# The norms of the stream on GpSimd in pieces, and the spread of the inverse sums on ScalarE

**Profile.** One profiled execution on the slowest core, in us unless ns is written; L12 is line 12 of the kernel. 1 busy time (PEld: TensorE's weight loads), 2 busy tenths in 40 slices (PEclk: granted clock), 3 DMA queues, 4 the chain that ended last, 5 costly groups with the idle time before them and its releaser, 6 DMA issues.

```text
span 2073.6 us, 42402 instructions
## 1 busy us (share of the span) xinstructions
PE 1862.0 (90%) x13166; PEld 1595.3 (77%) x13166; DVE 1393.3 (67%) x3687; ACT 1250.6 (60%) x3399; POOL 745.6 (36%) x1062
## 2 busy tenths in 40 slices
PE   6887777877879999989999997899999989999978
PEld 5655455655769998878999985789899878988967
DVE  5876688987456666666666666566666666666664
ACT  5866687988246656646666553266666556666631
POOL 4423445345134333333333332143333333333330
PEclk8988898998999999999999998999999999999989
DMA  6212032350011000100010001000100001001000
GB/s 180 57 47 61 16 79 49 85 149 1 1 59 42 21 20 29 32 21 21 21 41 20 20 26 44 17 22 21 41 20 20 27 23 35 21 20 40 6 1 21
DMA packets 65300, 76.70 MB, mean 37 GB/s; under 512 B 6777, under 2 KB 52089, under 8 KB 65146
## 3 DMA queue, kind: packets, MB, share of 16 engines
q1 hardware_dynamic: 64458, 74.09, 12.5%
q10 hardware_dynamic: 688, 0.73, 0.1%
HBM read 48.58 MB, written 1.05 MB: 24 GB/s over the span
## 4 chain that ended last, share of the span: by engine, by line
PE 59%; DVE 5%; ACT 4%; issue 3%; DVEq 0%; POOL 0%; ACTq 0%
PE PS L1596 17%; PE PS L1612 9%; PE PS L1625 9%; PE PS L1534 8%; PE PS L1509 7%; PE PS L1523 4%; PE PS L1230 2%; PE PS L1582 1%; DVE vr_lo L1907 1%; ACT hf L1247 1%; ACT vr_hi L1705 1%; DVE gb_lo L1271 1%; DVE nmaxb L1939 1%; PE PS L1630 1%; DVE pT_lo L1918 0%
## 5 line engine op out<-in xcount | busy, mean ns | idle before, releaser
L1727 ACT ACTIVATE shared<-PS,nmaxb 128x257 f32<-128x257 f32 x512 | 238.8, 473 | 78.4 <-DVE nmaxb L1939 78.1
L845 ACT ACTIVATE W<-W,nmax 128x256 f32<-128x256 f32 x512 | 254.9, 503 | 26.2 <-DVE nmax L1138 25.9
L1819 POOL TENSOR_TENSOR shared<-shared,rsb 128x512 f32<-128x512 f32 x256 | 267.0, 1043 | 0.0
L1817 POOL TENSOR_TENSOR p_key<-shared,rsb 128x2 f32 (+1 forms) x256 | 49.7, 194 | 556.0 <-DVE rsb L1944 556.0
L1713 ACT ACTIVATE pT_hi<-PS 128x512 fp32r<-128x512 f32 x256 | 153.3, 599 | 159.3 <-PE PS L1523 158.1
L769 PE MATMUL PS<-ident,W 128*128 128x128 f32 x1024 | 179.8, 305 | 69.7 <-ACT W L845 31.3
L769 PEld LDWEIGHTS PS<-ident,W 128*128 128x128 f32 x1024 | 122.0, 153 | 117.7 <-issue 51.4
L1918 DVE TENSOR_TENSOR pT_lo<-PS,pT_hi 128x512 fp32r<-128x512 f32 x256 | 175.0, 684 | 23.0 <-ACT pT_hi L1713 23.0
L1939 DVE TENSOR_REDUCE nmaxb<-PS 128x2 f32<-128x514 f32 x256 | 175.6, 686 | 6.8 <-PE PS L1509 6.7
L1612 PE MATMUL PS<-pT_hi,vr_hi 128*128 128x256 f32 x512 | 156.3, 305 | 12.7 <-DVE vr_lo L1907 9.7
L1625 PE MATMUL PS<-wo_h,oT_hi 128*128 128x256 f32 x512 | 154.1, 301 | 13.2 <-DVE hf L1887 13.2
(11 more groups left out here) (259 smaller groups left out, 5930.0 us busy)
## 6 DMA issues: line engine op xcount, KB each, us to landing
k_st<-k_hl SPq DMA_DIRECT2D x96, 128.0 KB, 2.7
q_st<-q_hl SPq DMA_DIRECT2D x96, 128.0 KB, 2.6
stage_k<-in_wk SPq DMA_DIRECT2D x32, 256.0 KB, 3.5
stage_v<-in_wv SPq DMA_DIRECT2D x32, 256.0 KB, 4.4
stage_q<-in_wq SPq DMA_DIRECT2D x32, 256.0 KB, 4.1
stage_o<-in_wo SPq DMA_DIRECT2D x32, 256.0 KB, 2.7
mst<-in_w SPq DMA_DIRECT2D x4, 1024.0 KB, 6.4
mws<-in_s_w SPq DMA_DIRECT2D x2, 1024.0 KB, 6.2
```

The lines of the kernel that those rows point to most:

```text
L845: e = nc.scalar.activation(W[:, i % 6, qt * S:(qt + 1) * S], W[:, i % 6, qt * S:(qt + 1) * S], ACT.Exp, bias=nmax[:, i % 4, qt:qt + 1], sc ...
L1727: e = nc.scalar.activation(pb[:, sl, qt, 0:S + 1], PS[:, 2 * (s % 2) + qt, 0:S + 1], ACT.Exp, bias=nmaxb[:, sl, qt:qt + 1], accum_out=sumb ...
L1819: nc.gpsimd.tensor_tensor(pb[:, sl, :, 0:S], pb[:, sl, :, 0:S], rsb[:, sl, :].unsqueeze(2).to_broadcast([P, 2, S]), ALU.mult).then_inc(nor ...
```

**Timings so far.**

| | before |
|---|---|
| median of 3 runs | 2074.53 us |
| time of the profiled execution | 2075.54 us |
| span in the profile | 2073.6 us |
| TensorE busy | 1862.0 us (90%) |
| VectorE busy | 1393.3 us (67%) |
| ScalarE busy | 1250.6 us (60%) |
| GpSimd busy | 745.6 us (36%) |
| granted TensorE clock, mean | 0.957 |

**Computes.**

```python
# stage 0: 32 heads of 8 (8 key/value heads), norm after the residual sum
q = x @ Wq + bq;  k = ctx @ Wk + bk;  v = ctx @ Wv + bv
attn = softmax(q k^T / sqrt(8) + mask)
x = attn v @ Wo + bo + x
x = (x - mean) * rsqrt(var + 1e-6) * gamma + beta

# stages 1 and 2: 16 heads of 16; 1 is self-attention, 2 looks at ctx
h = layernorm(x, ln1_s, ln1_b)            # eps 1e-5
x = x + attention(h, h, h, mask) @ w_ao + b_ao
h = layernorm(x, ln2_s, ln2_b)
x = x + attention(h, ctx, ctx, mask) @ w_co + b_co

# MLP of the same layer
h = layernorm(x, ln3_s, ln3_b)
x = x + gelu(h @ w1 + b1) @ w2 + b2
# then two layers more: cross-attention with 16 heads of 128, twice, and an MLP
```

**Modification.** The spread of the inverse sums moves from GpSimd (step e+3 after the last unit e of the half block) to ScalarE (step e+4). The norm, which GpSimd issued whole in one step, becomes 7 pieces (stage 0's own norm) or 6 pieces (all others), one per step: pieces 0 to 2 hold a Newton iteration each (piece 0 the start as well), pieces 3 and 4 normalise one row tile each, and the last ones add or multiply rows. Their instructions are the same as before, with more counts on their semaphores. The second norm of stage 0 starts 8 steps after the first, where it was 5. The transposes of h are placed at 16 steps behind the output projection in stage 0 (12 before) and 8 in the others (7 before). Within a step GpSimd now does o_lo and the splits ahead of norm pieces. In the MLP, the second w2 job of the first half moves from step 271 to step 275, which puts the transposes of the last h ahead of it, and the w2 products wait for each f of the GELU as they come to it, and not for all eight at the start. The order in which q and k are sent to the stacks follows the order in which they are made. Left out of the diff are the lines that count pieces and orders.

```diff
@@ -339,7 +339,7 @@
     PRE_BANK = (7, 0, 1, 2, 3, 5)
     for ob in range(NOB):
         e = OB_LAST[ob]
-        for eng, at, what in (("v", 3, "recip"), ("p", 3, "spread"), ("pe", 5, "rx"), ("a", 6, "oc"), ("v", 7, "of"),
+        for eng, at, what in (("v", 3, "recip"), ("a", 4, "spread"), ("pe", 5, "rx"), ("a", 6, "oc"), ("v", 7, "of"),
                               ("a", 8, "oh"), ("p", 8, "ol")):
             put(eng, e + at, what, ob)
 
@@ -368,7 +368,7 @@
         for b in range(B):
             so = place(("o", a, b), LAST[blk(a, b)] + 10)
             NORM_AT[a, b] = so + 2
-            st = place(("h", a + 1, b), so + (12 if a == 0 else 7))
+            st = place(("h", a + 1, b), so + (16 if a == 0 else 8))
             if a < 2:
                 sq = place(("q", a + 1, b), st + 4)
                 sk = place(("k", a + 1, b), sq + 2)
@@ -395,10 +395,12 @@
 
     for (a, b), s in NORM_AT.items():
         put("v", s, "moments", a, b)
-        put("p", s, "norm", a, b)
+        for i in range(7 if a == 0 else 6):
+            put("p", s + i, "norm", a, b, i)
         if a == 0:
-            put("v", s + 5, "moments2", a, b)
-            put("p", s + 5, "norm2", a, b)
+            put("v", s + 8, "moments2", a, b)
+            for i in range(6):
+                put("p", s + 8 + i, "norm2", a, b, i)
     for a, s in WSPLIT_AT.items():
         for i, kind in enumerate("qkv"):
             put("a", s + i, "wsplit", a, kind)
@@ -408,7 +410,7 @@
 
 
     MLP_W1 = {0: [258, 260, 262, 263, 264, 265, 267, 268], 1: list(range(278, 286))}
-    MLP_W2 = {0: [270, 271], 1: [287, 288]}
+    MLP_W2 = {0: [270, 275], 1: [287, 288]}
     for h in range(HALF):
         for f, s in enumerate(MLP_W1[h]):
             put("pe", s, "w1", h, f)
...
@@ -534,7 +540,7 @@
                 a, b = BLK[n]
                 if n >= 2:
                     sp.wait_ge(score_done, LAST[n - 2] + 1)
-                for kind in "kq":
+                for kind in "kq" if SI["k", a, b] < SI["q", a, b] else "qk":
                     sp.wait_ge(sp_lo, SI[kind, a, b] + 1)
                     for g in range(4):
                         r = slice(32 * g, 32 * g + 32)
@@ -627,7 +633,7 @@
                     elif kind == "x":
                         t.wait_ge(xin_ld[b], 16)
                     else:
-                        t.wait_ge(xn_pool, LN_I[a, b] + 1)
+                        t.wait_ge(xn_pool, 2 * LN_I[a, b] + 2)
                     for dt in range(DT):
                         for r in range(2):
                             c = slice(dt * P, (dt + 1) * P)
@@ -740,7 +746,6 @@
 
             def down(h, r2):
                 t.wait_ge(mw_lo, 4)
-                t.wait_ge(g_ready, (h + 1) * FT)
                 t.wait_ge(ring_free, mlp_order.index(("w2", h, r2)) - 3)
                 ps = mlp_bank(("w2", h, r2))
                 for r in range(2):
@@ -748,6 +753,8 @@
                     c = slice(rt * P, (rt + 1) * P)
                     i = 0
                     for f in range(FT):
+                        if r2 == 0 and r == 0:
+                            t.wait_ge(g_ready, h * FT + f + 1)
                         for lhs, rhs in hi_passes(gs_hi[:, f, c], gs_lo[:, f, c], mw2h[:, f, :], mw2l[:, f, :]):
                             mm = nc.tensor.matmul(ps[:, r * D:(r + 1) * D], lhs, rhs, start=(i == 0), stop=(i == 3 * FT - 1))
                             i += 1
@@ -847,7 +854,16 @@
                                                  accum_out=sums[:, ob % 4, qt, col:col + 1])
                     e.then_inc(exp_done, 1)
                 for w in due["a"].get(s, ()):
-                    if w[0] == "oc":
+                    if w[0] == "spread":
+                        ob = w[1]
+                        h = heads_of(ob)
+                        a_.wait_ge(rs_done, ob + 1)
+                        if ob >= 2:
+                            a_.wait_ge(turn_done, TI["rx", ob - 2] + 1)
+                        nc.scalar.activation(rspread[:, ob % 2].rearrange("p q (h d) -> p q h d", d=P // h),
+                                             rsum[:, ob % 2, :, 0:h].unsqueeze(3).to_broadcast([P, 2, h, P // h]),
+                                             ACT.Copy).then_inc(spread, 1)
+                    elif w[0] == "oc":
                         ob = w[1]
                         a_.wait_ge(pv_done, (OB_LAST[ob] + 1) // 4)
                         if ob >= 2:
@@ -908,38 +924,51 @@
                 nc.gpsimd.tensor_scalar(mask_add[:, i % 2], mask[:, i % 2], 1.0, 10000.0, ALU.subtract,
                                         ALU.mult).then_inc(ma_ready, 1)
 
-            def root(which, a, b, eps):
+            def root(which, a, b, i):
 
                 r = slice(2 * b, 2 * b + 2)
                 k = NORM_I[which, a, b] * NORM_STEPS
-                p.wait_ge(mom_ready, NORM_I[which, a, b] + 1)
-                nc.gpsimd.tensor_scalar(vareps[:, r], moments[:, r, 1], eps, None, ALU.add).then_inc(p_step, 1)
+                if i == 0:
+                    p.wait_ge(mom_ready, NORM_I[which, a, b] + 1)
+                    nc.gpsimd.tensor_scalar(vareps[:, r], moments[:, r, 1], 1e-6 if (which, a) == ("norm", 0) else 1e-5, None,
+                                            ALU.add).then_inc(p_step, 1)
+                    p.wait_ge(p_step, k + 1)
+                    nc.gpsimd.tensor_scalar(rstd[:, r].bitcast(I32), vareps[:, r].bitcast(I32), -0.5, float(RSQRT_SEED),
+                                            ALU.mult, ALU.add).then_inc(p_step, 1)
+                k += 2 + 4 * i
+                p.wait_ge(p_step, k)
+                nc.gpsimd.tensor_tensor(newt[:, r], rstd[:, r], rstd[:, r], ALU.mult).then_inc(p_step, 1)
                 p.wait_ge(p_step, k + 1)
-                nc.gpsimd.tensor_scalar(rstd[:, r].bitcast(I32), vareps[:, r].bitcast(I32), -0.5, float(RSQRT_SEED),
-                                        ALU.mult, ALU.add).then_inc(p_step, 1)
-                k += 2
-                for _ in range(NEWTON):
-                    p.wait_ge(p_step, k)
-                    nc.gpsimd.tensor_tensor(newt[:, r], rstd[:, r], rstd[:, r], ALU.mult).then_inc(p_step, 1)
-                    p.wait_ge(p_step, k + 1)
-                    nc.gpsimd.tensor_tensor(newt[:, r], newt[:, r], vareps[:, r], ALU.mult).then_inc(p_step, 1)
-                    p.wait_ge(p_step, k + 2)
-                    nc.gpsimd.tensor_scalar(newt[:, r], newt[:, r], -0.5, 1.5, ALU.mult, ALU.add).then_inc(p_step, 1)
-                    p.wait_ge(p_step, k + 3)
-                    nc.gpsimd.tensor_tensor(rstd[:, r], rstd[:, r], newt[:, r], ALU.mult).then_inc(p_step, 1)
-                    k += 4
-                p.wait_ge(p_step, k)
-
-            def normalise(a, b):
+                nc.gpsimd.tensor_tensor(newt[:, r], newt[:, r], vareps[:, r], ALU.mult).then_inc(p_step, 1)
+                p.wait_ge(p_step, k + 2)
+                nc.gpsimd.tensor_scalar(newt[:, r], newt[:, r], -0.5, 1.5, ALU.mult, ALU.add).then_inc(p_step, 1)
+                p.wait_ge(p_step, k + 3)
+                nc.gpsimd.tensor_tensor(rstd[:, r], rstd[:, r], newt[:, r], ALU.mult).then_inc(p_step, 1)
+
+            def post_norm(b, i):
+
+                xr = X[:, 2 * b:2 * b + 2, :]
+                if i < 5:
+                    rt = 2 * b + i - 3
+                    p.wait_ge(p_step, (NORM_I["norm", 0, b] + 1) * NORM_STEPS)
+                    nc.gpsimd.tensor_scalar(X[:, rt, :], X[:, rt, :], moments[:, rt, 0:1], rstd[:, rt:rt + 1], ALU.subtract,
+                                            ALU.mult).then_inc(post_step, 1)
+                elif i == 5:
+                    p.wait_ge(post_step, 3 * b + 2)
+                    nc.gpsimd.tensor_tensor(xr, xr, gb_rows[:, 0:1, :].to_broadcast([P, 2, D]), ALU.mult).then_inc(post_step, 1)
+                else:
+                    p.wait_ge(post_step, 3 * b + 3)
+                    nc.gpsimd.tensor_tensor(xr, xr, gb_rows[:, 1:2, :].to_broadcast([P, 2, D]), ALU.add).then_inc(x_ready, 1)
+
+            def normalise(which, a, b, r):
 
                 li = LN_I[a + 1, b]
-                if li >= 2:
+                rt = 2 * b + r
+                p.wait_ge(p_step, (NORM_I[which, a, b] + 1) * NORM_STEPS)
+                if li >= 2 and r == 0:
                     p.wait_ge(misc_full, MI[H_ORDER[li - 2]] + 1)
-                for r in range(2):
-                    rt = 2 * b + r
-                    x = nc.gpsimd.tensor_scalar(xn[:, li % 2, r, :], X[:, rt, :], moments[:, rt, 0:1], rstd[:, rt:rt + 1],
-                                                ALU.subtract, ALU.mult)
-                x.then_inc(xn_pool, 1)
+                nc.gpsimd.tensor_scalar(xn[:, li % 2, r, :], X[:, rt, :], moments[:, rt, 0:1], rstd[:, rt:rt + 1], ALU.subtract,
+                                        ALU.mult).then_inc(xn_pool, 1)
 
             nc.gpsimd.memset(pace[:], 0.0).then_inc(setup_v, 1)
             nc.gpsimd.memset(ones_row[:], 1.0).then_inc(setup_v, 1)
```

(57 more changed lines are left out.)

**After the run.** The edit saved 2.7% of the run time.

| | before | after |
|---|---|---|
| median | 2074.48 us (2072.62 to 2077.73, 4 runs) | 2019.16 us (2016.40 to 2022.98, 4 runs) |
| ratio after/before | | 0.9733, 95% interval 0.9713 to 0.9753 |
| span in the profile | 2073.6 us | 2020.9 us |
| TensorE, VectorE busy | 1862.0, 1393.3 us | 1838.9, 1390.4 us |
| ScalarE, GpSimd busy | 1250.6, 745.6 us | 1252.3, 736.1 us |

The kernel is 55.3 us faster. The forecast was 2047 us, 27 us faster, with a range of 2026 to 2067: the side was right, and the size was half of it. No engine has less to do, except TensorE, whose busy time fell by 23 us with the same 13,166 matmuls: more of them ran at the higher clock.

What follows compares the result with a forecast made beforehand. It took no engine as full in the attention blocks: in-order engines held up by late GpSimd pieces. 38 us of waits less 11 us of ScalarE work gave 27 us off 2074.5: 2047 us, range 2026 to 2067.

Steps and rivals of the forecast that it cites:

- the stalls that it named: Twelve attention blocks: TensorE waiting for the spread behind a whole norm, 22.1 us; VectorE's second-norm statistics waiting for the first, 11.4 us.
- 38 us of waits: Attention blocks and MLP: all waits predicted to go, the spread's, VectorE's for the first norm, and the GELU's.
- 11 us of new work: Attention blocks: 24 spreads added on ScalarE at an assumed 0.45 us each.
- What goes away: TensorE's waits for the spread: Attention blocks: 22.1 us in 7 waits go, as ScalarE makes the spread one step later and should wait for nothing.
- VectorE's 11.4 us of waits: Attention blocks: second-norm statistics wait for GpSimd's first norm, 4 waits of about 3 us; eight steps behind should remove them.
- 11 us more on ScalarE: Attention blocks: the spreads' cost, taken as added time because ScalarE is close to the limit where the pipeline runs freely.
- The MLP, 4.8 us: MLP: the wait for the last GELU pieces, 4.8 us in two waits, is shared out over f.
- The second step: MLP: the second down product covers the split of the last h; no size of its own given.
- follow-on waits: Attention pipeline: more than 27 us would come if the restored rhythm also removed these; no size given.

**Why the prediction was wrong in size.**

**The direction and the engine in whose way it stood: right.** The forecast was 27 us faster because GpSimd's whole norms held up the rest of a pipeline with free engines. It measured 55.3 us faster (ratio 0.9733, 0.9713 to 0.9753), and the stalls that it named are gone. The 27 us were 38 us of waits less 11 us of new work. The runs give 47.9 us for the attention stages and some 8.5 for the MLP, and nothing that shows for the new work.

**The main cause, which the prediction did not have as such: places in the table of steps.** The second norm of stage 0 was placed only five steps behind the first, and so two steps ahead of the next spread. Moved to eight steps, one behind that spread, with the transposes of its result four steps later (and one step later in the other two stages), and with nothing else changed but the order of q and k that follows, it took the kernel from 2076.89 to 2029.06 us, all that the attention stages gained: the changed kernel with only its MLP edits undone takes 2029.21 us. In the traces 31.5 us of this come in blocks 1 to 3. The norm does not begin later in time for it (104.4 against 104.0 us in block 1). VectorE no longer stands 3.3 us in front of the first norm's end, and the spread no longer stands behind the second norm, where its input was ready at 106.0 us and it ran at 111.65. The transposes' place was not tried without the norm's, but it does act: 6.6 us come in half blocks 11 and 12 (37.7 us before, 31.1 after), in a stage without a second norm, where the moved transposes shift a norm and the weight splits in the table, and a wait of 6.1 us for the spread becomes 0.8. The Trainium skill, Perfetto Trace Analysis, section Tensor Engine Instruction, says that ScalarE, VectorE and GpSimd take their instructions strictly in order; this trace agrees, with those 5.6 us.

**"What goes away: TensorE's waits for the spread, since ScalarE now makes it."** They went, but it is not ScalarE that is needed for it. With the spread put back on GpSimd the kernel takes 2017.5 us (ratio 0.9718), as with it on ScalarE (0.9733). Moved alone, without the new places, it brings 32.9 us (2044.25 us), so it is one of two cures for the same stall, and the lesser one: it leaves VectorE's 11.4 us of waits, and takes 15 us more than the new places. The norm in pieces is no cure at all: issued whole at the new places the kernel takes 2017.5 us (0.9722).

**The sum of the waits, 22.1 + 11.4 us for the attention stages: mis-sized.** These 33.5 us went, and the stages gave 47.9 us. The prediction counted the two waits that name GpSimd. The same stalls also show as TensorE waiting for VectorE's copies, in waits of up to 4.4 us (27.0 us in all before, 13.3 us after), and in slower matmuls behind them. In blocks 1 to 3, 18.8 us of waits for GpSimd stand for 31.5 us of time, of which 17.9 are idle time of TensorE and 13.6 are the same matmuls at a higher pace. Two stalls a block were links of one chain: the end of the first norm releases VectorE's statistics, these the second norm, and that the spread. Keeping TensorE busy in the stalls (2075.95 us, ratio 0.9995) showed that its lower clock between the two is no cause by itself, as what it gives back there is waited out behind GpSimd. How much of the surplus the lower clock behind the second stall causes, and how much is queueing, is open.

**"11 us more on ScalarE": wrong as a term of the time.** The 24 spreads take 9.7 us there, near the estimate, and cost nothing that shows: with the spread back on GpSimd the ratio is lower by 0.0015 or 3 us, within the intervals. ScalarE was busy 40 to 48 of 50 us in the attention stages after the change, and the spreads fit into what was left. Had this term been left out, the forecast would have been 2036 us.

**The MLP, 4.8 us: mis-sized.** With its edits undone the kernel is 8.5 to 11 us slower. The two waits on the GELU are 4.0 us on the matmuls and are gone. The second step, that a w2 product would cover the split of the last h, was said and given no price: that wait is 3.1 us before and 4.0 us in the kernel with the MLP put back, and a wait of 1.1 us is left in its place. The remainder is sixteen matmuls that ran 0.21 us apart behind the gap and 0.12 without it, 1.5 us. That makes 8.4 us.

**The range** ended at 2026 us, 7 us above the result; the prediction named follow-on waits as the way to more and gave them no room.

**What to carry to other kernels.**

In a pipeline of in-order engines with no full one, read who waits in a chain and not only who is named: a wait for the least busy engine (GpSimd, 33 to 39% busy here between 100 and 250 us) shows up again as waits for the engines behind it, and here the time gained was 1.4 times the waits that named it (47.9 against 33.5 us). Ask first whether a consumer is placed before its input can be there, and ahead of work that is ready; putting it three steps later, with its transposes behind it, cost nothing that shows and was worth more than moving work to another engine or cutting it into pieces. Then read the whole table after such a move: here the moved transposes also shifted a norm of the next stage from step 161 to 157, and weight splits to behind a spread, and two half blocks became 6.6 us shorter by it. Work added to an engine that others still hold up (ScalarE, 80 to 95% busy) need not show in the time.

**What the runs showed of the hardware.**

The matmuls behind a wait of TensorE can be slower, so that it takes more of TensorE's time than its length: after a wait of 4.36 us four transposes took 1.12 us that take 0.66 at other times, and sixteen value matmuls 1.94 us that take 1.07. Before the change the profile's clock records hold TensorE at the lower level (1.2 GHz) for 51 us between 50 and 266 us, with the new places alone for 10 us. The Trainium skill, TensorE: Matmul & The Clock Gate, section on HAM oscillation, describes a wait that repeats and lets the engine start at the low clock each time; this trace agrees, block by block: each of blocks 1 to 3 has its stall and its stretch at the lower level, recorded from 115.2, 176.7 and 238.1 us. The records come late: the stretch that begins with the transposes at 105.10 us is recorded from 115.2 us, and in the kernel with its MLP edits undone the matmuls that are slow from 483.8 to 487.2 us are recorded from 495.0 to 498.4.

Idle transposes in a stall can keep the level: behind the 24 in block 1, which took 2.78 us, the next four ran in 0.66 us. In this kernel it gave no time (2075.95 us against 2076.89).
